# Three placements in one fused chain: an order of queue entries, the queue of six weight loads, and the slots of side work

### Which function is being tuned?

```python
# block 0, 1, 3: 16 heads of 18; mod = six rows from the condition vector
mod = silu(c) @ w_ada + b_ada
h = modulate(layernorm(x), shift1, scale1)
q, k, v = split(h @ w_qkv + b_qkv)
x = x + gate1 * (softmax(q @ k.T * hd**-0.5) @ v @ w_proj + b_proj)
h = modulate(layernorm(x), shift2, scale2)
x = x + gate2 * mlp(h)          # block 0: 4 experts of 288 -> 1152 -> 288, top 2 of 4 by a gate; blocks 1, 3: one MLP
# block 2, between the second and the third of them
U, _ = qr(P)                    # P is 288 x 64
R = expm(A)                     # A is 64 x 64, skew, its triangle is silu(cond) @ W.T + b
x = x + (x @ U @ R - x @ U) @ U.T
```

### Which lines change?

Three groups of edits, all to when and where work is issued; every product and every transfer is the same in number and size.

1. SyncE at the start of each layer: `maxima(G0, 0)` and the first `put_ones` come before `stack(B * l, 2)`; before they came after it.
2. The loads of the modulation weights of layers 1 and 2 and of the four pieces of the skew weights are issued by ScalarE, in `gate_out` and `skew_out`, right behind the small stores there; before, GpSimd issued them ahead of its QR loop, behind waits for TensorE's products.
3. Slots of layer 0. Eight Householder steps run in b = 0, and experts 0 and 1 have two for each batch element; before there were none in b = 0, and three for each batch element in experts 0 and 1. The M and G products for layer 2, the skew rows and the exponential come earlier (SK in tiles 10 to 15 of b = 0, before in tiles 12 of b = 0 to 2 of b = 1; X from tile 1 of b = 1, before from tile 8). SyncE brings the gates and the skew matrix in one group earlier, and VectorE waits for the gates ahead of b = 1, before at the first `residual`.

```diff
--- before.py
+++ after.py
@@ -44,23 +44,16 @@
 NCOL = COL_FC + NE * NJ
 LN_STEPS = 20
 FWD_KT = (0, 2)
-FWD_J = ((1, 4, 7), (1, 4, 7), (2, 6), (2, 6))
-FWD_AT = (B - 1) * NG * len(FWD_KT)
-
-
-def reflections_before(e):
-
-    return FWD_AT + B * sum(len(FWD_J[i]) for i in range(e))
-
-
-assert reflections_before(NE) == RD and B * NG * TT == RD
+FWD_J = (2, 6)
+FWD_AT = B * NG * len(FWD_KT)
+assert FWD_AT + NE * B * len(FWD_J) == RD and B * NG * TT == RD
 RSQRT_MAGIC = 0x5F3759DF
 WF = 16 * RD
 SKEW = ((0, 0, 8, 0), (0, 8, 8, 0), (1, 0, 8, 16), (1, 8, 8, 16), (2, 0, 16, 32), (3, 0, 16, 48))
-SKEW_AT = [(0, 3, 0, "C"), (0, 3, 1, "A"), (0, 3, 1, "C"), (0, 3, 2, "A"), (1, 0, 1, "A"), (1, 0, 2, "A")]
-EXP_AT = NG * TT + 2 * TT
+SKEW_AT = [(2, 2, "A"), (2, 2, "C"), (2, 3, "A"), (2, 3, "C"), (3, 2, "A"), (3, 3, "A")]
+EXP_AT = NG * TT + 1
 MOD_AT = {(0, 0, "C"): [("M", (1, 0))], (0, 1, "C"): [("M", (1, 1))], (0, 2, "C"): [("G", (1, 0))], (0, 3, "A"): [("G", (1, 1))],
-          (1, 2, "C"): [("M", (2, 0))], (1, 3, "C"): [("M", (2, 1))], (2, 0, "C"): [("G", (2, 0))], (2, 1, "A"): [("G", (2, 1))]}
+          (1, 1, "C"): [("M", (2, 0))], (1, 2, "C"): [("M", (2, 1))], (1, 3, "A"): [("G", (2, 0))], (1, 3, "C"): [("G", (2, 1))]}
 SPARE = 3
 LATE = {0: [("T2", 0)], 1: [("T2", 1)], 3: [("T2", 2)], 4: [("lg", 0)], 5: [("lt", 0)], 6: [("top2", 0)]}
 
@@ -109,11 +102,11 @@
         out.append((kind, arg))
     if l == 0 and b == 0:
         out.extend(MOD_AT.get((g, kt, place), []))
-    if l == 0 and (b, g, kt, place) in SKEW_AT:
-        out.append(("SK", SKEW_AT.index((b, g, kt, place))))
+    if l == 0 and b == 0 and (g, kt, place) in SKEW_AT:
+        out.append(("SK", SKEW_AT.index((g, kt, place))))
     if l == 0 and place == "A" and 0 <= (b * NG + g) * TT + kt - EXP_AT <= TAYLOR - 1 + DOUBLINGS:
         out.append(("X", (b * NG + g) * TT + kt - EXP_AT))
-    if place == "B" and (l == 0 and b and kt in FWD_KT or l == 1):
+    if place == "B" and (l == 0 and kt in FWD_KT or l == 1):
         out.append(("HH", g * TT + kt if l else g * len(FWD_KT) + FWD_KT.index(kt)))
     return out
 
@@ -387,10 +380,10 @@
                 G0 = NG * B * l
                 stack(B * l, 0)
                 stack(B * l, 1)
-                stack(B * l, 2)
                 sp.wait_ge(S["oT_ones"], l + 1)
                 put_ones(0)
                 maxima(G0, 0)
+                stack(B * l, 2)
                 put_ones(1)
                 if l:
                     sp.wait_ge(S[f"mod_stored{l}"], 32)
@@ -399,7 +392,7 @@
                     for g in range(NG):
                         if l == 0 and b == 0 and g == 2:
                             load_projection(0)
-                        if l == 0 and b == 1 and g == 1:
+                        if l == 0 and b == 1 and g == 0:
                             for u in range(2):
                                 sp.wait_ge(S[f"skew_stored{u}"], 3 * 16)
                             sp.wait_ge(S["mod_stored0"], 32)
@@ -459,12 +452,6 @@
             pool.dma_start(hA[:, :, :], a["P"].rearrange("(c p) d -> p c d", p=CW)).then_inc(S["ld_p"], 16)
             g.memset(skew[:, :, :], 0.0).then_inc(S["skew_zero"], 1)
 
-            def load_wf(k):
-
-                src = a["w_skew"][:, k * WF:(k + 1) * WF]
-                pool.dma_start(wf[k % 2][0:CW, :, :], src[0:C].rearrange("(c p) n -> p c n", p=CW)).then_inc(S[f"ld_wf{k}"], 16)
-                pool.dma_start(wf[k % 2][CW:CW + 1, KC - 1, :], src[C:C + 1]).then_inc(S[f"ld_wf{k}"], 16)
-
             pool.wait_ge(S["ld_const"], 16 * 6)
             half, neg, nrm, sg, den = (hs[:, i:i + 1] for i in range(5))
             g.memset(half, 0.5).then_inc(S["hh_init"], 1)
@@ -477,16 +464,6 @@
             g.tensor_copy(U[0:RD, 0, :], ident[0:RD, 0:RD]).then_inc(S["hh_init"], 1)
             g.affine_select(hmask[:, :], hmask[:, :], [[-1, RD]], ALU.is_ge, 0.0, 0, 1).then_inc(S["hh_init"], 1)
             pool.wait_ge(S["hh_init"], 8)
-            pool.wait_ge(S["gate_mm"], 2)
-            load_ada(pool, 1)
-            pool.wait_ge(S["gate_mm"], 4)
-            load_ada(pool, 2)
-            pool.wait_ge(S["gate_mm"], 6)
-            load_wf(0)
-            load_wf(1)
-            pool.wait_ge(S["skew_mm"], 4)
-            load_wf(2)
-            load_wf(3)
             pool.wait_ge(S["ld_p"], 16)
             n = [0]
 
@@ -712,7 +689,7 @@
 
                 def reflect(s):
 
-                    done = (b - 1) * NG * len(FWD_KT) + s if l == 0 else b * (RD // B) + (RD + s)
+                    done = b * (FWD_AT // B) + s if l == 0 else b * (RD // B) + (RD + s)
                     n = bank_free("HH", s, "hh_cp", done + 1)
                     wait_alone(pe, S["hh_ready"], done + 1, S["pe_passed"])
                     over_partitions(n, (2 - l) * RD)
@@ -901,8 +878,8 @@
                         fc2(p - first, False, it - 1, NJ - 1)
                     if j >= 2:
                         fc2(p, first, it, j - 2)
-                    if moe is not None and j in FWD_J[moe]:
-                        s = b * len(FWD_J[moe]) + (reflections_before(moe) + FWD_J[moe].index(j))
+                    if moe and j in FWD_J:
+                        s = it * len(FWD_J) + (FWD_AT + FWD_J.index(j))
                         if reads is not None:
                             spare_free(reads, "hh_cp", s + 1)
                         wait_alone(pe, S["hh_ready"], s + 1, S["pe_passed"])
@@ -967,15 +944,14 @@
                 for e in range(NE if l == 0 else 1):
                     p = e if l == 0 else NE + l - 1
                     if e == 0:
-                        moe = e if l == 0 else None
-                        mlp(p, 0, True, False, AHEAD, moe, reads, lambda j: rotation_matrices(j, reads) if l == 1 else None)
-                        mlp(p, 1, False, True, 0, moe, reads, last[3])
-                        mlp(p, 2, False, True, 0, moe, reads)
-                        mlp(p, 3, False, True, 0, moe, reads)
+                        mlp(p, 0, True, False, AHEAD, l == 0, reads, lambda j: rotation_matrices(j, reads) if l == 1 else None)
+                        mlp(p, 1, False, True, 0, l == 0, reads, last[3])
+                        mlp(p, 2, False, True, 0, l == 0, reads)
+                        mlp(p, 3, False, True, 0, l == 0, reads)
                         continue
-                    mlp(p, 0, True, True, 0, e, None)
+                    mlp(p, 0, True, True, 0, l == 0, None)
                     with pe.Fori(1, B) as b:
-                        mlp(p, b, False, True, 0, e, None)
+                        mlp(p, b, False, True, 0, l == 0, None)
                 fc2(p, False, B * p + B - 1, NJ - 1)
 
 
@@ -995,6 +971,16 @@
                 A(wqh[:, :, :], wqraw[:, 0:2, :], ACT.Copy).then_inc(S["wq_hi"], 1)
                 A(wqt[:, :], wqraw[:, 2, :], ACT.Copy).then_inc(S["wq_hi"], 1)
 
+            def load_ada_next(l):
+
+                load_ada(act, l)
+
+            def load_wf(k):
+
+                src = a["w_skew"][:, k * WF:(k + 1) * WF]
+                act.dma_start(wf[k % 2][0:CW, :, :], src[0:C].rearrange("(c p) n -> p c n", p=CW)).then_inc(S[f"ld_wf{k}"], 16)
+                act.dma_start(wf[k % 2][CW:CW + 1, KC - 1, :], src[C:C + 1]).then_inc(S[f"ld_wf{k}"], 16)
+
             def gate_out(l, u, bank_):
 
                 act.wait_ge(S["gate_mm"], 2 * l + u + 1)
@@ -1007,6 +993,11 @@
                 A(row, ps[0:B, bank_, 0:C], ACT.Copy).then_inc(S["gate_cp"], 1)
                 act.wait_ge(S["gate_cp"], 2 * l + u + 1)
                 act.dma_start(modd[l, :, (3 * u + 2) * C:(3 * u + 3) * C], row).then_inc(S[f"mod_stored{l}"], 16)
+                if u and l + 1 < NL:
+                    load_ada_next(l + 1)
+                elif u:
+                    load_wf(0)
+                    load_wf(1)
 
             def skew_out(n, bank_):
 
@@ -1018,6 +1009,9 @@
                 act.wait_ge(S["skew_out"], n + 1)
                 act.dma_start(vd.rearrange("b (i j) -> b i j", j=RD)[:, 16 * k + r:16 * k + r + rows, j:RD],
                               vsb[:, n % 2, 0:rows * (RD - j)].rearrange("b (i j) -> b i j", j=RD - j)).then_inc(S[f"skew_stored{n % 2}"], 16)
+                if n == 3:
+                    load_wf(2)
+                    load_wf(3)
 
             qkv_weights_high(0)
             gate_out(0, 0, 3)
@@ -1192,8 +1186,8 @@
                         weights_high(p + (k == 0), k)
                     if j >= done:
                         hidden_tile(l, e, it, j)
-                    if l == 0 and j in FWD_J[e]:
-                        products_out(SPARE, b * len(FWD_J[e]) + (reflections_before(e) + FWD_J[e].index(j)))
+                    if l == 0 and j in FWD_J:
+                        products_out(SPARE, it * len(FWD_J) + (FWD_AT + FWD_J.index(j)))
                     if extra:
                         extra(j)
 
@@ -1442,8 +1436,6 @@
 
                 def residual(t, i, bb):
 
-                    if t == 0 and bb == 0:
```

(2 more changed lines are left out.)

### What did one profiled run look like?

The page is one execution under the profiler, slowest core; times in us unless marked ns, Lnnn a source line. Parts: engine busy times, 40 slices in busy tenths (PEclk is TensorE's granted clock), DMA queues, the critical chain, the costliest instruction groups (busy, mean ns, idle before and its releaser), DMA issues.

```text
span 2028.9 us, 30253 instructions
## 1 busy us (share of the span) xinstructions
PE 1829.6 (90%) x10259; PEld 1196.8 (59%) x10259; DVE 1218.1 (60%) x2619; ACT 958.4 (47%) x1739; POOL 540.0 (27%) x1431
## 2 busy tenths in 40 slices
PE   5798999989999999999679999989987788989998
PEld 4452445436898989898334444448963344434697
DVE  3654777755455464645567777725546677775544
ACT  2144545555444454544155565554432556555542
POOL 0001444555666653534023233430000000000000
PEclk9578989998999999999689999969996889999899
DMA  6335211212010020200222212111003222221100
GB/s 193 107 86 139 87 58 62 69 50 76 1 44 21 0 64 1 64 1 0 95 76 80 67 53 85 35 62 51 1 1 114 67 70 76 64 78 49 48 13 36
DMA packets 69969, 118.99 MB, mean 59 GB/s; under 512 B 8144, under 2 KB 31451, under 8 KB 69780
## 3 DMA queue, kind: packets, MB, share of 16 engines
q1 hardware_dynamic: 65348, 105.00, 16.5%
q0 software_dynamic: 2064, 8.80, 1.8%
q10 hardware_dynamic: 2416, 3.42, 0.5%
HBM read 85.28 MB, written 31.73 MB: 58 GB/s over the span
## 4 chain that ended last, share of the span: by engine, by line
PE 63%; DVE 13%; DMA 8%; SPq 6%; ACT 5%; issue 4%; POOL 0%; DVEq 0%; ACTq 0%
PE ps L873 17%; PE ps L884 16%; PE ps L756 6%; PE ps L745 5%; DMA qk_rows<-qk 5%; DVE mx L1415 5%; PE ps L645 4%; PE ps L696 4%; SPq L376 3%; ACT pT L1102 2%; PE ps L732 2%; DMA qs<-nmT 2%; PE ps L652 1%; SPq L384 1%; PE ps L685 1%
## 5 line engine op out<-in xcount | busy, mean ns | idle before, releaser
L1415 DVE TENSOR_REDUCE mx<-ps 128x1 f32<-128x512 f32 x768 | 485.4, 683 | 126.6 <-PE ps L732 118.5
L1102 ACT ACTIVATE pT<-ps 128x512 f32<-128x512 f32 x768 | 416.1, 593 | 292.8 <-PE ps L745 287.2
L732 PE MATMUL ps<-ks,qs 54*128 54x512 f32 x768 | 338.2, 523 | 68.5 <-DMA ks<-qk_rows 47.0
L745 PE MATMUL ps<-qs,ks 56*128 56x512 f32 x768 | 321.3, 495 | 56.9 <-ACT pT L1102 35.6
L1361 DVE TENSOR_TENSOR gl<-gf,gh 128x512 fp32r<-128x512 f32 x216 | 149.9, 695 | 273.2 <-ACT gh L1033 271.1
L1032 ACT ACTIVATE gf<-ps,cols 128x512 f32<-128x512 f32 x216 | 148.8, 689 | 339.7 <-PE ps L873 339.2
L745 PEld LDWEIGHTS ps<-qs,ks 56*128 56x128 f32 x768 | 129.0, 198 | 270.7 <-ACT pT L1102 145.1
L884 PE MATMUL ps<-w2h,gh 128*128 128x288 f32 x864 | 255.7, 296 | 1.6 <-DVE tmpx L1448 1.3
L884 PE MATMUL ps<-w2h,gl 128*128 128x288 f32 x864 | 254.7, 295 | 0.0
L884 PE MATMUL ps<-w2l,gh 128*128 128x288 f32 x864 | 254.1, 294 | 0.0
L756 PE MATMUL ps<-pT,vaug 128*32 128x512 f32 x1536 | 227.9, 664 | 0.0
(11 more groups left out here) (185 smaller groups left out, 2805.7 us busy)
## 6 DMA issues: line engine op xcount, KB each, us to landing
qk_rows<-qk SPq DMA_DIRECT2D x96, 252.0 KB
qs<-qk_rows SPq DMA_DIRECT2D x96, 144.0 KB
ks<-qk_rows SPq DMA_DIRECT2D x96, 144.0 KB
w1raw<-in_w SPq DMA_DIRECT2D x18, 576.0 KB, 4.1
w2raw<-in_w SPq DMA_DIRECT2D x18, 432.0 KB, 4.9
qs<-qk_rows SPq DMA_DIRECT2D x96, 72.0 KB
ks<-qk_rows SPq DMA_DIRECT2D x96, 72.0 KB
wfc<-in_w_skew POOLq DMA_DIRECT2D x4, 1152.0 KB, 9.8
```

The lines of the kernel that those rows point to most:

```text
L732: ins = mm(bank(MAX_BANKS[v % 3]), qs[at:at + KMAX, buf, h // 2, qt * P:(qt + 1) * P], ks[at:at + KMAX, buf, h // 2, :], start=True, stop= ...
L745: ins = mm(bank(2 + i % 2), ks[at:at + KROW, b % 2, h // 2, kt * P:(kt + 1) * P], qs[at:at + KROW, b % 2, h // 2, :], start=True, stop=Tru ...
L1102: A(pT[:, kt % 2 * HG + i, :], bank(2 + i % 2), ACT.Exp, scale=SCALE).then_inc(S["exp_done"], 1)
L1415: V.tensor_reduce(mx[:, g % NG, qt, column(i):column(i) + 1], bank(MAX_BANKS[(NU * g + qt * HG + i - first) % 3]), AX.X, ALU.max).then_inc ...
```

### What were the times without the change?

| | before |
|---|---|
| median of 3 runs | 2035.46 us (2030.6 to 2042.82) |
| the profiled execution | 2030.6 us, span 2028.9 us |
| TensorE busy | 1829.6 us, 90% of the span |
| VectorE busy | 1218.1 us, 60% |
| ScalarE busy | 958.4 us, 47% |
| GpSimd busy | 540.0 us, 27% |
| mean granted clock of TensorE | 0.925 |
| chain that ended last | PE 63%, DVE 13%, DMA 8%, SPq 6%, ACT 5%, issue 4% |

### What was expected?

The prediction took a chain through SyncE's list to set the time at each layer's start: 2035.5 us + 25 for three layer starts + 2 for the rest, about 2062 us, range 2043 to 2082.

### What happened to the run time?

Run time went up by 0.96%.

| | before | after |
|---|---|---|
| median, 12 runs each | 2031.88 us (2027.13 to 2042.82) | 2049.17 us (2044.84 to 2063.91) |
| ratio | | 1.0096, 95% interval 1.0069 to 1.0122 |
| the profiled execution | 2030.6 us, span 2028.9 us | 2041.06 us, span 2039.3 us |
| mean granted clock of TensorE | 0.925 | 0.927 |

The change makes the kernel 0.96% slower, by the ratio some 19.5 us (14.0 to 24.8 us); the medians differ by 17.3 us. The profiled execution after is not one of the twelve and is faster than all of them: it stands only 10.4 us above the profiled one before. So single profiles are used here to find where time moved, and the sums are judged by the ratios.

What follows compares the result with a forecast made beforehand.

Steps and rivals of the forecast that it cites:

- The main cause: At each layer's start, SyncE's list waits for group 0's maxima before group 2's store, making TensorE's first tile 8.5 us later.
- The term for the layer starts: SyncE's list at the start of each of three layers: three times 8.5, or about 25 us more.
- the 3.4 us: SyncE at a layer's start: issuing the four DMAs of group 0's maxima, ahead of group 2's store, takes 3.4 us.
- Little overlaps it: Layer starts: little overlaps the about 25 us, because no other product stands ahead of TensorE's first maximum tile.
- The rest, +2 us forecast: Everything besides the layer starts: weight loads, early gates wait, earlier exponential and moved products, taken together as +2 us.
- eight Householder steps fewer in the experts: Experts and b = 0: TensorE is nearly always busy in the experts, so eight steps fewer there are paid in b = 0.
- the same work elsewhere: Moved Householder, modulation and skew products: the same work in another place, part of the +2 us.
- The wait for group 3: Layer 0: TensorE's 8.3 us wait for group 3's maxima; earlier ScalarE loads may lift it or meet the stores.
- 3 to 8 us: Start of b = 1: possible cost of VectorE's early wait for the gates and the earlier exponential behind the skew rows.

### Why was the forecast right in direction, and which terms were off?

**The main cause, foreseen.** The kernel is 0.96% slower because SyncE, which works its list in order, now waits at the start of each layer for the turned maxima of group 0 before it stores and reloads the q/k rows of group 2. TensorE's first tile alternates score and maximum tiles and so needs both. In layer 0 its first maximum tile moved from 82.25 to 89.56 us, and TensorE stood 8.0 us for the stacked rows. With this order alone changed the kernel was 1.0091 times as long as before (1.0064 to 1.0119), with the whole change 1.0096 times; with the whole change but the old order it was 0.9997 times (0.9975 to 1.0019). And of the moved group it is the store's trip to DRAM that costs: with the store left ahead of the wait for the maxima and only the eight loads behind it, the ratio was 1.0007 (0.9987 to 1.0026).

**The term for the layer starts was too large.** Forecast were three times 8.5, about 25 us; measured are 18.6 us (13.1 to 24.3 us) with the order alone changed. The parts in layer 0: the maxima went out at 74.7 us, not 74.2 us; their four issues took 2.5 us, not 3.4 us; from the store's issue to the loads' it was 6.2 us, not 6.5 us; from there to the tile 6.1 us, not 6.65 us. The tile came at 89.56 us, not 90.8 us, so 7.3 us late and not 8.5. The largest miss is the 3.4 us. It had been read where the maxima follow at once on eight loads and two rows of ones; in the three layers of the kernel before they took 3.44, 3.10 and 2.75 us there. Where they follow on eight loads alone the same trace has 2.5 us nearly every time, so loads on their way don't explain the longer time, and its cause stays open.

**"Little overlaps it" was right.** With the order alone changed, tile 1 of layer 0 started 7.0 us later than before, expert 1 still 7.3 us later, and the shift grew by about 7 us in each further layer. Nothing on the way absorbed it. With the whole change layer 0 is less plain: against the same kernel with the old order, tile 1 started 3.8 us later but b = 1 only 1.5 us later, in one profile of each.

**The rest, +2 us forecast, was -0.6 us (-5.1 to +3.9 us).** Its pieces were larger than it. The forecast that eight Householder steps fewer in the experts would be paid in b = 0 was right in sum, as far as the interval can tell: with the steps and the queue of the weight loads alone changed the ratio was 0.9993 (0.9972 to 1.0014), experts 0 and 1 were 6.1 us shorter and b = 0 was 7.0 us longer. But that they are only "the same work elsewhere" was not the whole of it. Experts 0 and 1, before and then after (stretch, length, busy us and count of PE, PEld, DVE, ACT, POOL, clock, DMA share, GB/s):

```profile
472.90:607.70 134.80, 130.93 (x762) 114.00 (x759) 71.03 (x152) 63.48 (x105) 80.57 (x189) 1.00 0.11 36
607.70:728.10 120.40, 118.89 (x711) 107.18 (x710) 64.02 (x119) 54.58 (x93) 80.28 (x193) 1.00 0.09 28
```

```profile
476.30:607.10 130.80, 129.39 (x755) 113.17 (x752) 70.57 (x151) 62.37 (x101) 54.17 (x126) 1.00 0.12 37
607.10:724.90 117.80, 117.80 (x703) 106.36 (x702) 65.03 (x119) 53.36 (x89) 57.02 (x132) 1.00 0.09 28
```

TensorE's busy time fell by 1.5 and 1.1 us, its idle time by 2.5 and 1.5 us. Before, it stood ahead of the steps' products in this part (us in total, times):

```profile
  issue: 7.3, 7
  POOL hr L510: 1.5, 1
```

Weight load and matmul are counted each, so by an estimate it is about half as much for TensorE, or some 4 us. After, there is no such wait. In three of the 24 steps before, TensorE stood 0.74, 0.96 and 1.51 us and began 0.10 to 0.15 us after GpSimd's last instruction for that step, as here:

```profile
613.90 0.24 POOL L510 TENSOR_TENSOR hr<-hp 96x28 f32<-96x28 f32 x1
614.29 0.43 PE L622 MATMUL ps<-hr,hones 96*96 96x128 f32 x2 [1.51 <-POOL hr L510]
```

So GpSimd's vector part, at three steps in a pass of about 30 us, came late for these three, 3.2 us in all; at two steps it doesn't. In the one other step with a wait, of 0.67 us, GpSimd had ended 11.6 us earlier, and that wait is not its doing.

**The wait for group 3 went, and part of it came back.** Before, TensorE stood 8.3 us for the maxima of group 3 in layer 0. The forecast left open whether the earlier weight loads would free them or meet SyncE's stores. Both happened. SyncE before, store and then the loads that wait for it; then after, twice; then ScalarE's issue of the first piece of each pair of skew weights after:

```profile
179.21 1.60 SPq L359 DMA_DIRECT2D qk_rows<-qk  x2
184.81 1.45 SPq L376 DMA_DIRECT2D qs<-qk_rows  x4
```

```profile
161.72 1.58 SPq L352 DMA_DIRECT2D qk_rows<-qk  x2
172.78 1.47 SPq L369 DMA_DIRECT2D qs<-qk_rows  x4
...
185.28 1.59 SPq L352 DMA_DIRECT2D qk_rows<-qk  x2
196.64 1.45 SPq L369 DMA_DIRECT2D qs<-qk_rows  x4
```

```profile
158.44 0.34 ACTq L981 DMA_DIRECT2D wfc<-in_w_skew  x1
...
181.84 0.33 ACTq L981 DMA_DIRECT2D wfc<-in_w_skew  x1
```

A store of the same size, with its landing, went from 5.6 us to 11.1 and 11.4 us, with 2.3 MB of skew weights issued some 3 us ahead of each. With the whole change but the old order it was 10.8 and 10.9 us. With the weights on ScalarE's queue but in their old slots, which put none of them just ahead of these stores, it was 5.6 and 6.2 us: the queue alone doesn't do it. By the Trainium skill, DMA: Bandwidth & Descriptors, section Queues, rings and completion order, the queues of SyncE and ScalarE are rings on the same 16 DMA engines, which go round among them a packet at a time; the store that doubles from 5.6 to 11.1 us agrees with that. The second store is ahead of the maxima of b = 1 in SyncE's list, so they came late: TensorE waited 4.2 us for them, until 203.6 us, at the start of b = 1. VectorE stood beside it for the gates:

```profile
205.94 1.29 DVE L1409 TENSOR_REDUCE mx<-ps 128x1 f32<-128x512 f32 x2 [5.96 <-DMA gates<-mod_rows]
```

For this wait, together with the earlier exponential, 3 to 8 us had been forecast as a possible cost at the start of b = 1. VectorE did wait 6.0 us, but TensorE hardly lost by it: the first tile of b = 1 took 7.2 us against 5.7 us before, two tiles on it was made up (12.6 us for both against 12.7 us), and all of b = 1 took 0.7 us less than before. The size of the wait was right, its price was not.

**What stays open.** The profiled execution after is only 10.4 us longer than that before, with 19.5 us by the ratio. The starts of the three layers, up to tile 1, cost about 19.5 us in it too (7.0, 7.0 and 5.5 us); 6.6 us came back in experts 0 and 1, and the rest moved by a few us elsewhere. Stretches that an edit leaves alone move that much from one profile to the next: with the steps and the queue alone changed, the shift went from +3.7 us at expert 2 to +9.6 us at the last pass of the last MLP. How much of the experts' gain survives in a typical run wasn't settled: runs with everything but the order changed are no faster beyond their interval.

### What carries over to other kernels?

Where one engine issues the transfers of a pipeline in order, a wait in its list delays all that stands behind it: put a store whose landing something waits for ahead of a wait for another engine, and let only short issues stand behind. Here the whole group behind the wait cost 18.6 us, and the loads alone behind it 1.4 us, not to be told from nothing. Before judging an order, ask of the first instruction that stalls which transfers it needs, and sum issue, landing and issue again for the last of them; large loads put just ahead of a store on another queue lengthen that sum too. Take each term from a row where the transfer has the same neighbours as in the new order: four issues were read as 3.4 us and took 2.5 us. And a long wait of an engine is not yet a cost: VectorE's 6.0 us for the gates left nothing two tiles on.

### What did the runs show of the hardware?

- In layer 0 the stores of the q/k rows for groups 1 and 2 of b = 1 took 5.6 us before, from their issue to the loads that wait for their landing, and 11.1 and 11.4 us with 2.3 MB of weights issued 3 us earlier on another engine's queue (10.8 and 10.9 us in a second kernel).
- Four issues of the 4 KB maxima took 2.5 us nearly everywhere, also straight behind eight stacked loads. Straight behind eight loads and two rows of ones they took 3.44, 3.10 and 2.75 us in the three layers of the kernel before.
- TensorE began 0.10 to 0.15 us after the end of the GpSimd instruction that it had waited for, three times.
